# Heads 6 and 7 of a batch exponentiated between its first and second eviction of turned probabilities

## The chip, the core and the metric

The kernel runs on one core of one Trainium2 chip, in float32 with some operands in split float32, float16 or bfloat16. The metric is device time in microseconds (us) of one execution, lower being better; the value quoted is the median of several executions. One more execution was taken with the hardware profiler, and all durations below come from it. Engines are named as in the profile: PE is TensorE, DVE is VectorE, ACT is ScalarE, POOL is GpSimd, SP is SyncE.

## The reference, cut to what matters

Eight sequences ("batches", B = 8) of T = 128 tokens and 256 features go through two residual blocks. The first is a linear layer with a low-rank adapter, a state-space mixer of 32 heads and an output projection; it fills the first 360 us or so and the change does not touch it. The second, per batch, is windowed attention against a paged cache and a two-layer network with ternary weights:

```python
scores = jnp.einsum('bghtd,bgsd->bghts', qg, k_all) * SCALE
scores = jnp.where(allowed[:, None, None, :, :], scores, -jnp.inf)
p = jax.nn.softmax(scores, axis=-1)
o = jnp.einsum('bghts,bgsd->bghtd', p, v_all).reshape(Bx, H, Tx, HD)
...
h = _bitlinear(x, w1)
h = jax.nn.gelu(h, approximate=False)
out = _bitlinear(h, w2)
```

There are 8 query heads of 32 features, 4 groups of keys, and each token sees 128 earlier keys, which lie in a window of 256 columns.

## The kernel before, in words

Every engine has its own hand-written instruction list, and semaphores tie the lists together; no scheduler decides anything. The list of an engine is executed in order, so an instruction that waits holds up all that stand behind it on that engine.

The second block works batch by batch, n = 0 to 7, as a software pipeline over all engines. For batch n:

- PE: `scores` (L1728) makes the scores of 8 heads in PSUM banks 1 to 4. `masked` on DVE (L1302) adds the mask, writes each head's 128 x 256 scores to `nwt[:, n % 2]` and keeps the row maximum `nb`.
- ACT: `exps` (L828) exponentiates the 8 heads in place, one 128x256 instruction per head.
- PE: `probabilities` (L1765) turns (transposes) the exponentials, two heads at a time. Such a quarter q = 0 to 3 is four 128x128 transposes into PSUM bank 5 (q even) or 6 (q odd). It waits until the exps of heads 2q and 2q + 1 are done, and, except at the start, until the eviction that used the same bank last is done (semaphore `s_pte`): quarter 2 waits for eviction 0, quarter 3 for eviction 1.
- ACT: `probabilities_out` (L845) evicts quarter q from its bank to `tr`, one 128x512 copy each. These are the four evictions of turned probabilities.
- PE: `weighted` (L1827) multiplies `tr` with the values and with ones (for the row sums) after eviction 3. DVE's `weights_out` (L1344 to L1353) divides. PE's `attention_out` (L1773) is the output projection of attention.
- The network follows one to three batches behind: `ffn_input` (L1749), `hidden` (L1784), the Gelu on ACT (L873), the quantisation on DVE (L1317 to L1327), `rounded` (L1796) and `ffn_output` (L1845) on PE.

PE's own list around the change, per batch n: `scores(n+1)`, `ffn_output(n-3)`, `attention_out(n-1)`, quarters 0 and 1, `rounded(n-2)`, quarter 2, `ffn_input(n-1)`, quarter 3, `keys(n+2)`, `hidden(n-1)`, `weighted(n)`. The pieces of the network that would have a negative index are absent, so batch 1 has neither `rounded` nor `ffn_output`, and batch 2 has no `ffn_output`; both of these stand ahead of or between the quarters in batches 3 to 6. Batch 7 has no `scores` and no `keys`.

ACT's own list, per batch n (L857 to L881): the four evictions; a load of the Gelu table together with a dummy activation (L859, absent in batch 0); `keys_out(n+2)` (L837), a copy; the Gelu of batch n-1 (L873); then `exps(n+1)`, ahead of whose first instruction the table of the exponential is loaded (also shown as L828).

In the words below, an eviction k is the eviction of quarter k, and a period is the time from one load of the Gelu table to the next.

Of the kernel before, what the change touches and what calls it, by code (L numbers as in the profile page):

```python
# [26 lines left out]
B, T, DM = 8, 128, 256  # L27
# [13 lines left out]
AH, AG, HD = 8, 4, 32  # L41
# [54 lines left out]
def build(nc, d, out):  # L96
    ctx = ExitStack()
    with ctx:
# [6 lines left out]
        def sems(names):  # L105
            return [sem("s_" + name) for name in names.split()]
# [102 lines left out]
        s_kt, s_kte, s_sc, s_max, s_nb, s_exp = sems("kt kte sc max nb exp")  # L209
# [430 lines left out]
        def _(act):  # L640
# [176 lines left out]
            query_roots(QL + 2)  # L817
            query_roots(QL + 3)

            def exps(n):  # L820

                s = n % 2
                act.wait_ge(s_nb, n + 2 if n else 1)
                for h in range(AH):
                    if n == 0 and h == AH // 2:
                        act.wait_ge(s_nb, 2)
                    sl = slice(h * NKEY, (h + 1) * NKEY)
                    nc.scalar.activation(nwt[:, s, sl], nwt[:, s, sl], ACT.Exp, bias=nb[:, s, h:h + 1],  # L828
                                         scale=SM_SCALE).then_inc(s_exp, 1)

            def keys_out(n):

                act.wait_ge(s_kt, n + 1)
                if n >= 2:
                    act.wait_ge(s_sc, 4 * n - 4)
                w = 2 * P if n < 2 else 4 * P
                nc.scalar.copy(kq[:, n % 2, 0:w], bank[:, 0, 0:w]).then_inc(s_kte, 1)  # L837

            def probabilities_out(n, q0, q1):

                for q in range(q0, q1):
                    act.wait_ge(s_pt, 4 * n + q + 1)
                    if n >= 2:
                        act.wait_ge(s_pv, n - 1)
                    nc.scalar.copy(tr[:, n % 2, q * 512:(q + 1) * 512], bank[:, 5 + q % 2, :]).then_inc(s_pte, 1)  # L845
# [6 lines left out]
            keys_out(0)  # L852
            keys_out(1)
            exps(0)
            for n in range(B + 1):
                if n < B:
                    probabilities_out(n, 0, 4)  # L857
                    if n:
                        nc.scalar.activation(std[:, 0:1], ones[:, 0:1], ACT.Gelu)  # L859
                else:  # L860
                    act.wait_ge(s_xt, B)
                    act.wait_ge(s_h, B - 2)
                    nc.scalar.activation(xqT[:, (B - 1) % 2, :, :].rearrange("p k n -> p (k n)"), bank[:, 7, 0:P].bitcast(F16),
                                         ACT.Identity, bias=magic[:, 2:3]).then_inc(s_xte, 1)
                if n + 2 < B:
                    keys_out(n + 2)
                if n:
                    m = n - 1
                    if m >= 2:
                        act.wait_ge(s_gq, m - 1)  # L870
                    if m < B - 1:
                        act.wait_ge(s_h, m + 1)
                        nc.scalar.activation(hid[:, m % 2, :], bank[:, 5:7, :].rearrange("p a n -> p (a n)"),  # L873
                                             ACT.Gelu, scale=back[:, 0, m:m + 1]).then_inc(s_gelu, 1)
                    else:
                        for c in range(2):
                            act.wait_ge(s_h, m + 1 + c)
                            nc.scalar.activation(hid[:, m % 2, c * 512:(c + 1) * 512], bank[:, 5 + c, :],
                                                 ACT.Gelu, scale=back[:, 0, m:m + 1]).then_inc(s_gelu, 1)
                if n + 1 < B:  # L880
                    exps(n + 1)  # L881
            act.wait_ge(s_gt, B - 1)
            act.wait_ge(s_f, B - 3)
            high_halves(B - 2)
# [1066 lines left out]
```

## Time and profile before

| | us |
|---|---|
| median of 3 executions | 476.25 (475.9 to 476.81) |
| the profiled execution's own time | 474.31 |
| its span, first to last instruction | 472.5 |
| PE busy | 445.5 (94% of the span) |
| DVE busy | 346.5 (73%) |
| ACT busy | 240.9 (51%) |
| POOL busy | 137.2 (29%) |

The profiled execution is 1.94 us faster than the median, and 1.81 us of its time lie outside the span. The shares are averages over the whole program, whose two blocks have different limits: what holds for the second block has to be read from its own stretch, about 382 to 457 us.

### The profile page before, as it was taken

What the parts mean: (1) busy time and instruction counts of PE and PEld (TensorE: products, weight loads), DVE (VectorE), ACT (ScalarE), POOL (GpSimd) and SP (SyncE); (2) the same over time, 40 slices, a digit from 0 to 9 for tenths busy, and PEclk for the clock granted to TensorE, in tenths of its full rate; (3) what the DMA queues carried; (4) which work ended last, traced back from release to release, by engine and by line L of the source; (5) the groups of instructions that cost most, each with busy time, mean ns of one, the idle gap of its engine ahead of it and who ended that gap; (6) DMA issues with size and microseconds to landing.
All of it is one profiled execution on the core that took longest, in us unless ns stands there. A gap on an engine that the chain in (4) does not pass through costs nothing.

```text
span 472.5 us, 9606 instructions
## 1 busy us (share of the span) xinstructions
PE 445.5 (94%) x3490; PEld 362.0 (77%) x3490; DVE 346.5 (73%) x722; ACT 240.9 (51%) x450; POOL 137.2 (29%) x150
## 2 busy tenths in 40 slices
PE   6999999999999999999999999989999888888874
PEld 2579889889889889889789788878888555565552
DVE  1498794995976877967958947964564867899966
ACT  1363554454444534634535534324236468999972
POOL 1774522412502403303303100627431387000000
PEclk9999999999999999999999999999999999999999
DMA  6646334323423521432333100621100111000000
GB/s 230 250 122 219 110 104 89 85 93 89 105 83 78 133 77 57 133 89 79 104 97 75 44 1 1 252 108 34 57 22 13 47 35 51 8 12 23 15 12 33
DMA packets 27050, 38.63 MB, mean 82 GB/s; under 512 B 3013, under 2 KB 22985, under 8 KB 26640
## 3 DMA queue, kind: packets, MB, share of 16 engines
q1 hardware_dynamic: 25616, 35.98, 25.5%
q0 software_dynamic: 1408, 2.33, 1.9%
q8 instruction: 14, 0.23, 0.2%
q14 instruction: 12, 0.10, 0.1%
HBM read 36.96 MB, written 2.23 MB: 83 GB/s over the span
## 4 chain that ended last, share of the span: by engine, by line
PE 79%; ACT 11%; DVE 5%; issue 3%; DMA 1%; POOL 0%; SPq 0%; DVEq 0%; ACTq 0%
PE bank L1608 9%; PE bank L1527 7%; PE bank L1507 7%; PE bank L1575 7%; PE bank L1509 6%; PE bank L1510 6%; PE bank L1542 5%; ACT nwt L828 3%; PE bank L1556 3%; PE bank L1555 3%; PE bank L1554 3%; PE bank L1543 3%; PE bank L1544 3%; PE bank L1566 3%; PE bank L1765 2%
## 5 line engine op out<-in xcount | busy, mean ns | idle before, releaser
L987 DVE TENSOR_TENSOR_SCAN dec<-dec,con 128x1024 f32<-128x1024 f32 x32 | 76.2, 2380 | 1.2 <-DMA dec<-dec_scratch 1.2
L659 ACT COPY bcT<-bank 128x512 f32<-128x512 f32 x64 | 37.6, 588 | 48.8 <-PE bank L1510 48.7
L1608 PE MATMUL bank<-woutT,y_T 128*128 128x257 f32 x256 | 58.0, 380 | 0.0
L696 ACT ACTIVATE sz<-bank 128x512 f32<-128x512 f32 x32 | 19.1, 598 | 73.8 <-PE bank L1544 70.4
L1013 DVE TENSOR_TENSOR gT<-bank,dec 128x512 f32<-128x512 f32 x64 | 40.8, 680 | 21.0 <-PE bank L1527 20.6
L1608 PEld LDWEIGHTS bank<-woutT,y_T 128*128 128x128 f32 x256 | 47.8, 190 | 6.4
L1507 PE MATMUL bank<-h0hi,wbc_hi 128*128 128x512 f32 x128 | 52.5, 410 | 0.0
L1509 PE MATMUL bank<-h0lo,wbc_hi 128*128 128x512 f32 x128 | 50.1, 392 | 0.0
L1510 PE MATMUL bank<-h0hi,wbc_lo 128*128 128x512 f32 x128 | 49.9, 390 | 0.0
L1025 DVE TENSOR_TENSOR ysum<-bank,xd 128x512 f32<-128x512 f32 x32 | 22.1, 690 | 32.2 <-PE bank L1575 22.1
L551 POOL TENSOR_SCALAR woutT<-woutT,gam 128x256 f32<-128x256 f32 x16 | 14.8, 925 | 103.8 <-PE bank L1575 103.8
L1542 PE MATMUL bank<-h0hi,wxz_hi 128*128 128x256 f32 x128 | 39.4, 308 | 0.0
L1527 PE MATMUL bank<-bcT 64*128 64x128 f32 x512 | 37.2, 285 | 0.0
L1554 PE MATMUL bank<-wxz_hi,h0hi 128*128 128x256 f32 x128 | 36.2, 283 | 0.0
L1555 PE MATMUL bank<-wxz_lo,h0hi 128*128 128x256 f32 x128 | 36.2, 283 | 0.0
L1556 PE MATMUL bank<-wxz_hi,h0lo 128*128 128x256 f32 x128 | 36.2, 283 | 0.0
L1527 PEld LDWEIGHTS bank<-bcT 64*128 64x128 f32 x512 | 31.1, 187 | 6.6 <-issue 5.6
L1544 PE MATMUL bank<-h0hi,wxz_lo 128*128 128x256 f32 x128 | 36.1, 282 | 0.0
L1543 PE MATMUL bank<-h0lo,wxz_hi 128*128 128x256 f32 x128 | 36.1, 282 | 0.0
L1575 PE MATMUL bank<-gT,x_sb 128*64 128x128 f32 x512 | 35.0, 279 | 0.1
L1575 PEld LDWEIGHTS bank<-gT,x_sb 128*64 128x64 f32 x512 | 27.3, 136 | 5.5 <-issue 5.2
L1507 PEld LDWEIGHTS bank<-h0hi,wbc_hi 128*128 128x128 f32 x128 | 24.0, 187 | 9.6 <-ACT bcT L659 2.8
(268 smaller groups left out, 1005.7 us busy)
## 6 DMA issues: line engine op xcount, KB each, us to landing
dec<-dec_scratch SPq DMA_DIRECT2D x32, 512.0 KB, 5.1
wbc<-in_wbc SPq DMA_DIRECT2D x8, 512.0 KB, 6.2
wxz<-in_wxz SPq DMA_DIRECT2D x8, 512.0 KB, 3.5
woutT<-in_woutT SPq DMA_DIRECT2D x1, 2080.0 KB, 11.8
nwt<-in_w SPq DMA_DIRECT2D x2, 1024.0 KB, 8.7
x<-in_x SPq DMA_DIRECT2D x2, 512.0 KB, 4.8
newkv_scratch<-kvrow SPq DMA_DIRECT2D x8, 128.0 KB, 1.7
out_x<-y_T SPq DMA_DIRECT2D x8, 128.0 KB, 1.7
```

Of the source, the lines that this page charges most:

```text
L987: nc.vector.tensor_tensor_scan(of, of, eye, 0.0, ALU.mult, ALU.add).then_inc(s_scan, 1)
L1507: nc.tensor.matmul(bank[:, u % 2, :], wbc_hi[:, k, ms], h0hi[:, k, sl], start=k == 0, stop=False)
L1509: nc.tensor.matmul(bank[:, u % 2, :], wbc_hi[:, k, ms], h0lo[:, k, sl], start=False, stop=False)
L1510: last = nc.tensor.matmul(bank[:, u % 2, :], wbc_lo[:, k, ms], h0hi[:, k, sl], start=False, stop=k == KD - 1)
L1527: last = nc.tensor.matmul(bank[:, 2 + 2 * s + e, b * PT + i * T:b * PT + (i + 1) * T], bcT[rows, i, ts], bcT[rows, 2 + i, ts], start=True, ...
L1542: nc.tensor.matmul(to, wxz_hi[:, k, zs], h0hi[:, k, pair], start=k == 0, stop=False)
L1543: nc.tensor.matmul(to, wxz_hi[:, k, zs], h0lo[:, k, pair], start=False, stop=False)
L1554: nc.tensor.matmul(to, h0hi[:, k, ts], wxz_hi[:, k, 0:GW], start=k == 0, stop=False)
L1555: nc.tensor.matmul(to, h0hi[:, k, ts], wxz_lo[:, k, 0:GW], start=False, stop=False)
L1556: last = nc.tensor.matmul(to, h0lo[:, k, ts], wxz_hi[:, k, 0:GW], start=False, stop=k == KD - 1)
L1575: last = nc.tensor.matmul(bank[e * HP:(e + 1) * HP, 6, i * PT + b * T:i * PT + (b + 1) * T], x_sb[:, s, b * GW + h * HP:b * GW + (h + 1) * ...
L1608: last = nc.tensor.matmul(bank[:, 4 + n % 2, 0:DM + 1], y_T[:, c, n * T:(n + 1) * T], woutT[:, c, 0:DM + 1], start=c == 0, stop=c == FT - 1)
```

## The change

In batches 1 to 6 the exps of the batch are issued in two parts. Those of heads 0 to 5 stay where they were, behind the Gelu of the preceding turn of the loop. Those of heads 6 and 7 are issued after eviction 0 of the same batch and ahead of eviction 1. Batches 0 and 7 keep all eight exps in one piece. Every other engine's list is the same, and so are all waits.

```diff
-            def exps(n):
+            def exps(n, h0=0, h1=AH):
 
                 s = n % 2
-                act.wait_ge(s_nb, n + 2 if n else 1)
-                for h in range(AH):
+                if h0 == 0:
+                    act.wait_ge(s_nb, n + 2 if n else 1)
+                for h in range(h0, h1):
...
             exps(0)
             for n in range(B + 1):
                 if n < B:
-                    probabilities_out(n, 0, 4)
+                    probabilities_out(n, 0, 1)
+                    if 0 < n < B - 1:
+                        exps(n, AH - 2, AH)
+                    probabilities_out(n, 1, 4)
...
                 if n + 1 < B:
-                    exps(n + 1)
+                    exps(n + 1, 0, AH - 2 if n + 1 < B - 1 else AH)
```

The first place is ACT's list in batches 1 and 2. Before, from the copy of the keys of batch 2 to the evictions of batch 2:

```order
L837 COPY kq<-bank 128x512 [waits s_sc,s_kt]
L828 ACTIVATE nwt<-nwt,nb 128x256 [waits s_nb]
L828 ACTIVATE nwt<-nwt,nb 128x256 x7
L845 COPY y_T<-bank 128x512 [waits s_pt] x4
L859 ACT_TABLE_LOAD
L859 ACTIVATE std<-ones 128x1
L837 COPY kq<-bank 128x512 [waits s_sc,s_kt]
L873 ACTIVATE y_T<-bank,back 128x1024 [waits s_h]
L828 ACT_TABLE_LOAD
L828 ACTIVATE nwt<-nwt,nb 128x256 [waits s_nb]
L828 ACTIVATE nwt<-nwt,nb 128x256 x7
L845 COPY y_T<-bank 128x512 [waits s_pv,s_pt] x4
```

The same stretch with the change, one batch and the start of the next (`y_T` is the memory that holds `tr`; lines of the changed kernel are 1 to 4 higher):

```order
L829 ACTIVATE nwt<-nwt,nb 128x256 x5
L846 COPY y_T<-bank 128x512 [waits s_pt]
L829 ACTIVATE nwt<-nwt,nb 128x256 x2
L846 COPY y_T<-bank 128x512 [waits s_pt] x3
L863 ACT_TABLE_LOAD
L863 ACTIVATE std<-ones 128x1
L838 COPY kq<-bank 128x512 [waits s_sc,s_kt]
L877 ACTIVATE y_T<-bank,back 128x1024 [waits s_h]
L829 ACT_TABLE_LOAD
L829 ACTIVATE nwt<-nwt,nb 128x256 [waits s_nb]
L829 ACTIVATE nwt<-nwt,nb 128x256 x5
L846 COPY y_T<-bank 128x512 [waits s_pv,s_pt]
```

Two exps of each batch moved behind one copy that waits for `s_pt`, and three copies now stand behind those exps. No table load was added between exp and copy or copy and exp.

The second place is PE's list from the end of one turn of the loop to quarter 2 of the next (here batch 3), before:

```order
L1728 MATMUL bank<-kq 128x256 [waits s_max,s_kte]
L1728 MATMUL bank<-kq 128x256 [waits s_max] x3
L1728 MATMUL bank<-kq 128x256 x4
L1845 MATMUL bank<-sqs,y_T 128x256 [waits s_o,s_gte]
L1845 MATMUL bank<-sqs,y_T 128x256 x7
L1773 MATMUL bank<-woT,y_T 128x256 [waits s_o]
L1773 MATMUL bank<-woT,y_T 128x256
L1765 MATMUL bank<-con,nwt 128x128 [waits s_gelu,s_pte,s_exp]
L1765 MATMUL bank<-con,nwt 128x128 x3
L1765 MATMUL bank<-con,nwt 128x128 [waits s_pte,s_exp]
L1765 MATMUL bank<-con,nwt 128x128 x3
```

The same stretch of PE with the change:

```order
L1732 MATMUL bank<-kq 128x256 [waits s_max,s_kte]
L1732 MATMUL bank<-kq 128x256 [waits s_max] x3
L1732 MATMUL bank<-kq 128x256 x4
L1849 MATMUL bank<-sqs,y_T 128x256 [waits s_o,s_gte]
L1849 MATMUL bank<-sqs,y_T 128x256 x7
L1777 MATMUL bank<-woT,y_T 128x256 [waits s_o]
L1777 MATMUL bank<-woT,y_T 128x256
L1769 MATMUL bank<-con,nwt 128x128 [waits s_gelu,s_pte,s_exp]
L1769 MATMUL bank<-con,nwt 128x128 x3
L1769 MATMUL bank<-con,nwt 128x128 [waits s_pte,s_exp]
L1769 MATMUL bank<-con,nwt 128x128 x3
```

Nothing moved there: quarters 0 and 1 still stand behind the output of the network of batch n-3 and the attention output of batch n-1, both of which wait for DVE (`s_o`).

## Rows read from the trace of the kernel before

**Rows 1.** Chain of waits, 370 us to the end: its sum by line.

```profile
by line: ACT nwt L828 15.3%; issue 11.9%; PE bank L1765 8.7%; PE bank L1692 6.7%; ACT y_T L845 6.6%; ACT L828 6.2%; ACT y_T L873 6.0%; ACT L859 6.0%; PE bank L1827 5.6%; PE bank L1784 2.6%; PE bank L1845 2.4%; ACT kq L837 2.3%; PE bank L177
```

**Rows 2.** Busy us of each engine in two stretches; then PEclk, DMA share, GB/s.

```profile
426.00:436.00 10.00, 8.81 (x94) 6.18 (x94) 9.13 (x35) 9.62 (x18) 0.00 (x0) 1.00 0.05 16
...
446.00:456.00 10.00, 7.23 (x74) 5.00 (x74) 8.95 (x34) 9.53 (x17) 0.00 (x0) 1.00 0.04 14
```

**Rows 3.** Timeline of ACT, batch 4: start us, duration us, what, [idle before].

```profile
416.11 1.28 ACT L859 ACT_TABLE_LOAD   x1
...
422.82 0.50 ACT L828 ACTIVATE nwt<-nwt,nb 128x256 f32<-128x256 f32 x1
...
423.21 0.50 ACT L828 ACTIVATE nwt<-nwt,nb 128x256 f32<-128x256 f32 x1
423.62 0.57 ACT L845 COPY y_T<-bank 128x512 f32<-128x512 f32 x1
...
424.08 0.58 ACT L845 COPY y_T<-bank 128x512 f32<-128x512 f32 x1
...
424.99 1.14 ACT L845 COPY y_T<-bank 128x512 f32<-128x512 f32 x2 [0.33 <-PE bank L1765]
426.15 1.28 ACT L859 ACT_TABLE_LOAD   x1
```

**Rows 4.** Timeline of DVE and PE in the same batch.

```profile
420.39 0.42 DVE L1353 TENSOR_TENSOR y_T<-bank,y_T 128x256 f32<-128x256 f32 x1
...
420.92 1.03 PE L1845 MATMUL bank<-sqs,y_T 128*128 128x256 bf16 x8 [0.72 <-issue]
...
422.65 1.04 PE L1765 MATMUL bank<-con,nwt 128*128 128x128 f32 x8
...
423.52 0.61 PE L1796 MATMUL bank<-ident,y_T 128*128 128x128 f16 x8
...
424.33 0.63 PE L1765 MATMUL bank<-con,nwt 128*128 128x128 f32 x4 [0.19 <-ACT y_T L845]
...
424.90 0.60 PE L1765 MATMUL bank<-con,nwt 128*128 128x128 f32 x4
```

**Rows 5.** Timeline of ACT and PE, batch 7.

```profile
446.23 1.28 ACT L859 ACT_TABLE_LOAD   x1
...
451.04 1.03 PE L1845 MATMUL bank<-sqs,y_T 128*128 128x256 bf16 x8 [1.79 <-issue]
...
452.77 1.04 PE L1765 MATMUL bank<-con,nwt 128*128 128x128 f32 x8
...
453.41 1.07 ACT L845 COPY y_T<-bank 128x512 f32<-128x512 f32 x2
```

**Rows 6.** Timeline of PE and ACT, batch 1.

```profile
392.84 1.04 PE L1765 MATMUL bank<-con,nwt 128*128 128x128 f32 x8
...
393.48 1.07 ACT L845 COPY y_T<-bank 128x512 f32<-128x512 f32 x2 [1.67 <-PE bank L1765]
...
393.96 0.59 ACT L845 COPY y_T<-bank 128x512 f32<-128x512 f32 x1
...
394.78 0.60 PE L1765 MATMUL bank<-con,nwt 128*128 128x128 f32 x4
...
396.03 1.28 ACT L859 ACT_TABLE_LOAD   x1
```

**Rows 7.** Timeline of PE and ACT, batch 2.

```profile
401.76 1.04 PE L1765 MATMUL bank<-con,nwt 128*128 128x128 f32 x8
...
403.15 0.62 PE L1796 MATMUL bank<-ident,y_T 128*128 128x128 f16 x8 [0.36 <-DVE y_T L1327]
...
403.54 1.04 ACT L845 COPY y_T<-bank 128x512 f32<-128x512 f32 x2
...
406.07 1.28 ACT L859 ACT_TABLE_LOAD   x1
```

**Rows 8.** Timeline of ACT where a 128x512 copy stands ahead of an exp.

```profile
388.03 0.60 ACT L837 COPY kq<-bank 128x512 f32<-128x512 f32 x1
388.51 0.53 ACT L828 ACTIVATE nwt<-nwt,nb 128x256 f32<-128x256 f32 x1
```

## The prediction

> **What bounds the kernel now.** I first read the sum of the chain of waits over the second block [rows 1]. ACT's exps, table loads, evictions and Gelu lead it; PE's turning of probabilities (L1765) is the largest piece that is not ACT's. So in this block, unlike in the whole program, ACT sets the time. The busy times by stretch say the same: from 426 to 436 us ACT is busy 9.62 of 10 us, PE 8.81, DVE 9.13 [rows 2].
>
> Then I read one period on ACT's timeline [rows 3]. Gelu table loads start at 416.11 and 426.15: 10.04 us per batch. The reader is to see three things. The exps of heads 6 and 7 start at 422.82 and 423.21, and eviction 0 at 423.62, so the two hold ACT for 0.80 us. Eviction 1 starts 0.46 us after eviction 0. Ahead of eviction 2 ACT idles 0.33 us: that is the hole into which one would like to put work.
>
> The same batch on PE [rows 4] explains the hole. Quarter 2 can only be turned once eviction 0 has emptied its bank: it starts at 424.33, 0.71 us after eviction 0 started. Quarter 3 needs bank 6, emptied by eviction 1; it starts at 424.90, 0.82 us after eviction 1 started, and the next Gelu table load comes 1.25 us after that (426.15).
>
> Last I asked how early PE could be with quarter 0. PE starts quarters 0 and 1 at 422.65, behind `ffn_output` and `attention_out`, which began at 420.92 after DVE's division (420.39 + 0.42 = 420.81) [rows 4]. None of these waits for an exp of this batch. The whole way starts with the end of eviction 3 of the batch before, which releases `hidden` and `weighted`. In batch 7, where ACT has no copy of keys and its exps end earlier, eviction 0 follows this way alone: table load 446.23, quarter 0 at 452.77, eviction 0 at 453.41, thus 7.18 us after the table load and 0.64 us after PE's start [rows 5]. In batch 4 it is 423.62 - 416.11 = 7.51 us; PE's start stands at 422.65 - 416.11 = 6.54 us, in batch 7 also at 6.54 us. So ACT has only 0.33 us of slack to win there.
>
> **The change, part by part.** Nothing is added or removed: 6 batches x 2 exps of 0.80 us in all per batch are moved. No DMA is moved and no queue but ACT's is passed; the order shown ahead says that no table load appears.
>
> (a) *Eviction 0 comes earlier where ACT held it up.* In batches 3 to 6 ACT could issue it 0.80 us earlier, 6.71 us after the table load, but quarter 0 is ready only at 7.18 us. The gain is 0.33 us; for the other 0.47 us ACT waits, and exps 6 and 7, as well as three evictions, are queued behind that wait. In batch 2, without `ffn_output`, PE starts at 401.76 and quarter 0 could be evicted 0.64 us later, at 402.40, while eviction 0 ran at 403.54 [rows 7]: the whole 0.80 us is gained (402.74). In batch 1 ACT already idled 1.67 us ahead of eviction 0, at 393.48, 0.64 us after PE's start [rows 6]: nothing is gained.
>
> (b) *Eviction 1 comes later after eviction 0*, by 0.80 us, in all six batches. A switch from copy to exp costs no extra that I can find: an exp starts 0.48 us after a copy of the same size [rows 8], a copy after a copy 0.46 us [rows 3]; exp to copy takes 0.41 us. I take 0 for the switches; the ends are 0 and 0.02 us per batch by rows 8, and below nothing is excluded since the engine runs in order.
>
> (c) *From eviction 1 to the end of the batch nothing gets shorter, except a little.* The hole was a wait for bank 5; the new order gives that bank time, but bank 6 is emptied 0.80 us later, and quarter 3 follows it. So the wait for a bank moves from eviction 2 to eviction 3. Quarter 3 started 0.82 us after eviction 1 because `ffn_input` stood ahead of it; quarter 2 shows that 0.71 us suffice after an eviction's start [rows 4]. `ffn_input` will now be over in time, so I credit 0.11 us per batch (bounds 0 and 0.11). In batch 1 the corresponding spacing is 394.78 - 393.96 = 0.82 us and the first spacing 0.48 us [rows 6].
>
> Sums, by the start of the next Gelu table load:
>
> - batches 3 to 6: -0.33 + 0.80 - 0.11 = +0.36 us each; a period of about 10.40 instead of 10.04 us; four of them, +1.44 us.
> - batch 2: -0.80 + 0.80 - 0.11 = -0.11 us. `rounded` (403.15 to 403.77) lies between quarters 1 and 2 [rows 7], but eviction 2 is not due before 402.74 + 0.46 + 0.80 + 0.46 = 404.46, so it is hidden; if it were not, the end 0 holds instead of -0.11.
> - batch 1: 0 + 0.80 - 0.11 = +0.69 us.
> - batches 0 and 7 and the end: 0. Batch 7 follows eviction 3 of batch 6 as before.
>
> What waits for ACT elsewhere is covered: `keys_out` sits behind a 1.28 us table load, and `masked` of batch n+1 needs only the turned quarters of batch n-1. Total: 1.44 - 0.11 + 0.69 = **+2.0 us**. The profiled execution (474.31 us, span 472.5) would come to 476.3; it stands 1.94 us below the median, so against the median 476.25 I forecast 478.3 us, 0.4% slower. Changes within 0.2% (0.95 us) are about what a measurement of this kernel cannot tell from none.
>
> The Trainium skill, Perfetto Trace Analysis, section Optimization Strategy, advises to find the gaps on the engine that binds and to see which semaphore ends them. By filling that gap alone the sum would be the faster rival's below. The trace agrees that there is a repeating gap of 0.33 us on ACT, but it also shows a second release of the same kind behind it.
>
> **Rivals.**
>
> *Faster: the hole is truly filled.* If quarter 3 needed not wait for eviction 1 (if it could be turned as soon as PE is free), batches 2 to 6 would each lose the 0.33 us hole, and batch 1 would pay 0.80 - 0.33 = 0.47: 5 x -0.33 + 0.47 = -1.2 us, 475.1 us. It decides where the time from the start of eviction 1 to the next table load, now 426.15 - 424.08 = 2.07 us [rows 3], falls by 0.33 us and eviction 0 does come 0.80 us earlier. For it: the hole recurs in every batch. Against it: the wait in `probabilities`, and only two banks. Chance 0.06. The Trainium skill's section named above is the advice behind this case.
>
> *No change: PE is not the limit of eviction 0.* If quarter 0 were ready 6.71 us after the table load in batches 3 to 6 too, they would cost what batch 2 does: 0.69 - 5 x 0.11 = +0.1 us, 476.4 us. For it: PE idles 0.72 us ahead of `ffn_output`, so its work is not packed. Against it: that idle time ends on DVE's division, and two batches with different work on ACT both show 6.54 us. Chance 0.12.
>
> *Much slower: eviction 0 gains nothing anywhere.* If PE's way grew with ACT's, each of batches 2 to 6 would pay 0.69 like batch 1: 6 x 0.69 = +4.1 us, 480.4 us. For it: PE's way to quarter 0 itself begins at ACT's eviction 3, so the two are tied. Against it: batch 7, where ACT was free earlier and eviction 0 came earlier too, at 7.18 us. PE's clock is no way into this case by the rows: it stays at 1.00, the 2.4 GHz level, through a gap of 1.79 us [rows 2, 5], and the new gaps are shorter. Chance 0.06.
>
> *The forecast*, +2.0 us: 0.76. Its own bounds: without the credit for `ffn_input` +2.7, with 0.02 per switch +2.1, and with PE's way 0.1 us shorter in four batches +1.6. That the change does not do what it says is excluded by the order.
>
> **Numbers.** The predicted time is the forecast's, 478.3 us. The range reaches from the no-change case at 476.4 up to the forecast's upper bound with the spread of medians, 479.4, and holds 0.88; leaving out the no-change case would hold only 0.76. Slower by over 0.2%: 0.76 + 0.06 = 0.82; within 0.2%: 0.12; faster: 0.06.
>
> **What would show it.** On ACT in batches 3 to 6: an idle time of about 0.47 us ahead of eviction 0, none ahead of eviction 2, and about 0.3 us ahead of eviction 3; eviction 0 at 7.18 us after the table load; quarter 3 at 0.71 us after eviction 1's start; a period of about 10.40 us. In batch 1 eviction 0 stays where it was and the next table load is 0.7 us later; batch 2 keeps its period within 0.1 us. I would be wrong if eviction 0 came at about 6.7 us, if no idle time stood ahead of eviction 3, or if a table load appeared among the evictions.

## The result and the profile after

The changed kernel takes 479.1 us (median of 7 executions, 478.29 to 480.18) against 475.92 us for the kernel before, measured beside it. The ratio is 1.007, 95% interval 1.0048 to 1.0092, that is +2.3 to +4.4 us. Slower was forecast and the time lies in the range, but the forecast +2.0 us (ratio 1.0042) lies below the interval: a part of the cost was missing.

The profiled execution has a span of 478.4 us against 472.5. ACT's timeline of the batch that answers to [rows 3], here from 419.18 on:

```profile
419.18 1.28 ACT L863 ACT_TABLE_LOAD   x1
...
423.48 2.50 ACT L829 ACTIVATE nwt<-nwt,nb 128x256 f32<-128x256 f32 x6
426.36 0.59 ACT L846 COPY y_T<-bank 128x512 f32<-128x512 f32 x1 [0.38 <-PE bank L1769]
426.84 0.91 ACT L829 ACTIVATE nwt<-nwt,nb 128x256 f32<-128x256 f32 x2
427.65 1.06 ACT L846 COPY y_T<-bank 128x512 f32<-128x512 f32 x2
429.03 0.59 ACT L846 COPY y_T<-bank 128x512 f32<-128x512 f32 x1 [0.32 <-PE bank L1769]
429.63 1.28 ACT L863 ACT_TABLE_LOAD   x1
```

Where one hole of 0.33 us stood ahead of eviction 2 there are now two: 0.38 us ahead of eviction 0 and 0.32 us ahead of eviction 3. Eviction 0 comes 426.36 - 419.18 = 7.18 us after the table load, the time of batch 7 in [rows 5]. PE's timeline of the same batch answers to [rows 4]:

```profile
425.72 1.04 PE L1769 MATMUL bank<-con,nwt 128*128 128x128 f32 x8
426.59 0.61 PE L1800 MATMUL bank<-ident,y_T 128*128 128x128 f16 x8
427.09 0.63 PE L1769 MATMUL bank<-con,nwt 128*128 128x128 f32 x4
427.60 0.29 PE L1753 MATMUL bank<-ident,y_T 128*128 128x128 f16 x2
428.37 0.63 PE L1769 MATMUL bank<-con,nwt 128*128 128x128 f32 x4 [0.48 <-ACT y_T L846]
```

PE starts quarter 0 at 6.54 us as before. Quarter 3 (428.37) now waits on PE for eviction 1, 0.72 us after that eviction's start at 427.65. The period is 429.63 - 419.18 = 10.45 us. The changed batches, read from one Gelu table load to the next (in batch 1 from eviction 0 to the load):

| | batch 1 | batch 2 | batches 3 to 6 |
|---|---|---|---|
| before | 2.55 | 10.04 | 10.04, 10.04, 10.04, 10.04 |
| changed | 3.27 | 9.97 | 10.51, 10.45, 10.47, 10.46 |
| forecast | +0.69 | -0.11 | +0.36 each |
| measured | +0.72 | -0.07 | +1.73 together |

Together +2.38 us, of a span that grew by 5.9. The other 3.5 us (395.43 - 393.48 = 1.95 and 18.05 - 16.48 = 1.57, both read below) stand in two stretches where nothing was changed. The table of busy times by stretch shows them (columns as in [rows 2], PEclk is third from the end):

```profile
384.00:390.00 6.00, 6.00 (x30) 4.54 (x26) 4.14 (x22) 3.77 (x8) 5.10 (x7) 0.50 0.15 49
426.00:436.00 10.00, 8.25 (x92) 5.81 (x92) 8.62 (x35) 9.27 (x17) 0.00 (x0) 1.00 0.05 16
...
470.00:475.00 5.00, 3.79 (x23) 2.90 (x23) 2.98 (x10) 1.80 (x2) 0.00 (x0) 0.50 0.00 0
```

From 384 to 390 us and from 470 to 475 us TensorE was granted 0.50, its 1.2 GHz level; in the middle 1.00, 2.4 GHz. The first stretch is batch 0, ahead of every changed instruction: eviction 0 of batch 1 comes at 395.43 instead of 393.48. The second is after batch 7: from the last Gelu table load to the end it took 478.4 - 460.35 = 18.05 us instead of 472.5 - 456.02 = 16.48.

The page's chain of waits over the whole program, before and after, by engine:

```profile
PE 79%; ACT 11%; DVE 5%; issue 3%; DMA 1%; POOL 0%; SPq 0%; DVEq 0%; ACTq 0%
```

```profile
PE 85%; DVE 6%; ACT 4%; issue 3%; DMA 1%; POOL 0%; SPq 0%; DVEq 0%; ACTq 0%
```

ACT's share went from 11% to 4% with the same work on it. This fits a loop through PE and DVE that has taken over, but the share does not show it: in the run below in which PE's way is made shorter and eviction 0 waits for ACT again, ACT's share is 3%. What limits eviction 0 is shown by that run's timeline.

### The profile page after: what moved, and what is told of

It is laid out like the page before. It is cut to its first block, busy times and chain, and to the rows that moved or that the text cites. A ratio compares the mean times of both kernels' runs of the same rounds, so it can differ in the third digit from the quotient of the medians.

```text
span 478.4 us, 9599 instructions
## 1 busy us (share of the span) xinstructions
PE 449.6 (94%) x3483; PEld 365.7 (76%) x3490; DVE 346.3 (72%) x722; ACT 241.5 (50%) x450; POOL 138.7 (29%) x150
## 4 chain that ended last, share of the span: by engine, by line
PE 85%; DVE 6%; ACT 4%; issue 3%; DMA 1%; POOL 0%; SPq 0%; DVEq 0%; ACTq 0%
PE bank L1612 9%; PE bank L1531 7%; PE bank L1511 7%; PE bank L1579 6%; PE bank L1513 6%; PE bank L1514 6%; PE bank L1546 5%; PE bank L1560 3%; PE bank L1559 3%; PE bank L1558 3%; PE bank L1547 3%; PE bank L1548 3%; PE bank L1831 3%; PE bank L1570 3%; PE bank L1769 2%
```

## The experiments

Each executed kernel comes with its mean granted clock over the span. Times at equal clock below are medians of the executions with that mean clock. "The kernel before" is always the one measured in the same job.

**Both kernels again.** No edit.

> The kernel before, once more, for its granted clocks over several executions. The changed kernel's profile shows two stretches at the lower clock level (382 to 390 us and the last 13 us) that cost about 1.9 and 1.6 us against the profile of before; the profile of before shows none. Theory A, the stretches are chance and fall on either kernel: this run shows mean clocks below 1.00 in about as many executions as the changed kernel, and 475.9 us. Theory B, they belong to the change: clocks of 1.00 in nearly all executions here.

> The changed kernel once more. By its periods the moved exps cost 0.72 - 0.07 + 1.73 = 2.4 us; clock stretches come on top. Theory A: ratio about 1.005 where as many executions are at full clock as in the kernel before. Theory B: ratio about 1.007 and clocks of 0.987 to 0.993 in every execution.

The kernel before: 476.14 us, ratio 0.9999 (0.9977 to 1.0020). Only one of its 12 executions had clock 1.00; six had 0.996. The low stretches are therefore no property of the changed kernel, and its profile before happened to be one of the rare clean executions. In a profile with clock 0.993 the kernel before shows both stretches too:

```profile
384.00:388.00 4.00, 4.00 (x25) 2.81 (x25) 3.97 (x24) 3.40 (x8) 3.45 (x4) 0.74 0.13 37
388.00:392.00 4.00, 4.00 (x53) 2.83 (x55) 1.38 (x8) 3.50 (x8) 3.48 (x5) 0.83 0.14 45
...
462.00:466.00 4.00, 1.54 (x8) 0.55 (x6) 3.43 (x11) 0.47 (x1) 0.00 (x0) 0.81 0.00 0
466.00:470.00 4.00, 2.79 (x20) 1.53 (x18) 2.78 (x8) 2.49 (x4) 0.00 (x0) 0.77 0.10 33
```

The changed kernel: 478.79 us, ratio 1.0052 (1.0034 to 1.0071), with 0.993 in 8 of 12 executions and 1.00 in one. Theory B falls, since the clock is rarely clean in the kernel before either; theory A falls short, since it is not low equally often: 0.996 or more in 2 of these 12 executions against 23 of 35 of the kernel before. The ratio alone decides nothing, since its interval holds the 1.005 of theory A and the 1.007 of theory B.

**Batch 1 left whole.**

```diff
-                    if 0 < n < B - 1:
+                    if 1 < n < B - 1:
                         exps(n, AH - 2, AH)
...
-                    exps(n + 1, 0, AH - 2 if n + 1 < B - 1 else AH)
+                    exps(n + 1, 0, AH - 2 if 1 < n + 1 < B - 1 else AH)
```

> The change without its split in batch 1. If batch 1 costs its 0.7 us because eviction 0 waited for PE anyway: eviction 0 to the next Gelu table load takes 2.55 us in batch 1 again instead of 3.27, batches 2 to 6 keep their periods of 9.97 and 10.46 us, and the sum is +1.7 us on the kernel before at equal clock. The rival, that batch 1 only looked slower because of the low clock just ahead of it: 3.27 us stays, or goes by itself.

Ratio 1.0045 (1.0026 to 1.0065). From eviction 0 of batch 1 to the next table load it is 397.47 - 394.91 = 2.56 us, and the later periods are 9.96, 10.51, 10.46, 10.45 and 10.46. The 0.7 us belong to the split of batch 1, not to the clock ahead of it, which was low in this profile too (0.66 from 384 to 388 us). In time, at clock 0.993, it is 477.81 against 475.85 us (4 and 2 executions), that is 2.0 where 1.7 was expected.

**The split in batch 1 alone.**

```diff
-                    if 0 < n < B - 1:
+                    if n == 1:
                         exps(n, AH - 2, AH)
...
-                    exps(n + 1, 0, AH - 2 if n + 1 < B - 1 else AH)
+                    exps(n + 1, 0, AH - 2 if n + 1 == 1 else AH)
```

> The split in batch 1 alone. Theory: eviction 0 of batch 1 to the next Gelu table load takes 3.27 us instead of 2.55, everything after is as before, +0.7 us at equal clock. The rival, that the later batches absorb it: less than 0.3 us.

The stretch takes 398.04 - 394.76 = 3.28 us and all later periods are 10.04, so nothing absorbs it. The medians alone would not show it: 476.3 against 476.05 us, ratio 0.9989 (0.9969 to 1.0009), because 5 of the 12 executions happened to be at clock 1.00 against 3 of 35. At equal clock it is slower: 475.36 against 474.20 us at 1.00, 476.56 against 475.59 at 0.996. That is about 1 us; the profile's 0.73 is the cleaner measure.

**PE's way made shorter, in the changed kernel and in the kernel before.** In both, `ffn_output` of batches 0 to 3, which stands ahead of quarter 0 in batches 3 to 6, does one chunk of 8. What the kernel leaves out is the rest of the network output of these batches, so its result is incomplete.

```diff
-                for c in range(c0, c1):
+                for c in range(c0, c1 if m >= 4 else 1):
...
-                                            start=c == 0, stop=c == FFT - 1)
+                                            start=c == 0, stop=c == FFT - 1 or m < 4)
```

> The change, with ffn_output of batches 0 to 3 cut from 8 chunks to 1, so that PE's way to quarter 0 is about 0.76 us shorter in batches 3 to 6; the network output of these batches is left incomplete. Theory (PE's way limits eviction 0): eviction 0 comes 6.7 us after the Gelu table load instead of 7.18, now held by ACT; periods fall from 10.46 to about 9.98 us, under the 10.04 of the kernel before, and about 1.9 us go in all. The rival, that the turn of the order on ACT itself costs the time (switches between exp and copy, or DVE): periods stay at 10.4 us or more.

> The kernel before, with ffn_output of batches 0 to 3 cut from 8 chunks to 1 as in the run on the change (the network output of these batches is left incomplete). Theory: here ACT holds eviction 0 at 7.51 us after the table load and PE's earlier arrival buys nothing; periods stay at 10.04 us and the time within 0.3 us of the kernel before at equal clock. The rival, that the cut itself saves time whatever the order: periods fall by up to 0.76 us.

In the changed kernel the periods of batches 3 to 6 fall from 10.46 to 9.97 us. ACT's timeline of batch 3:

```profile
414.88 0.56 ACT L846 COPY y_T<-bank 128x512 f32<-128x512 f32 x1
...
415.34 0.91 ACT L829 ACTIVATE nwt<-nwt,nb 128x256 f32<-128x256 f32 x2
...
416.15 1.05 ACT L846 COPY y_T<-bank 128x512 f32<-128x512 f32 x2
...
417.53 0.59 ACT L846 COPY y_T<-bank 128x512 f32<-128x512 f32 x1 [0.33 <-PE bank L1769]
```

The hole ahead of eviction 0 (414.88, 6.71 us after the load at 408.17) is gone; that ahead of eviction 3 stays. In the kernel before, the same cut leaves every period at 10.04 us and the time at ratio 0.9996 (0.9974 to 1.0017). So the cut saves 0.49 us per batch only where PE's way was the limit, and it was made the limit by the change. The rival named ahead of these runs, that the new order on ACT itself costs the time, falls: the order is the same and the periods are 9.97 us. The changed kernel so cut has ratio 1.0013 (0.9994 to 1.0031).

**One exp, one place later.** Head 7 alone, behind eviction 1, in batches 2 to 6.

```diff
-                    probabilities_out(n, 0, 1)
-                    if 0 < n < B - 1:
-                        exps(n, AH - 2, AH)
-                    probabilities_out(n, 1, 4)
+                    probabilities_out(n, 0, 2)
+                    if 1 < n < B - 1:
+                        exps(n, AH - 1, AH)
+                    probabilities_out(n, 2, 4)
...
-                    exps(n + 1, 0, AH - 2 if n + 1 < B - 1 else AH)
+                    exps(n + 1, 0, AH - 1 if 1 < n + 1 < B - 1 else AH)
```

> Only head 7's exp is moved, in batches 2 to 6, and behind eviction 1 instead of eviction 0. Theory (bank 6 must be emptied early, ACT has 0.33 us to win ahead of eviction 0, the hole ahead of eviction 2 takes one exp of 0.40): eviction 0 at 7.18, eviction 1 at 7.64, the exp at 8.10, eviction 2 at 8.55, quarter 3 started when the exp is done at about 8.64, next table load at 9.9 us; batches 3 to 6 take 9.91 instead of 10.04 us and batch 2 about 9.85: 0.7 us less than the kernel before. The rival, that any exp among the evictions costs more than the hole gives: periods of 10.04 us or more.

Timeline of ACT and PE in batch 4:

```profile
423.88 0.59 ACT L846 COPY y_T<-bank 128x512 f32<-128x512 f32 x1
...
424.36 0.52 ACT L829 ACTIVATE nwt<-nwt,nb 128x256 f32<-128x256 f32 x1
...
424.79 0.59 ACT L846 COPY y_T<-bank 128x512 f32<-128x512 f32 x1
...
424.93 0.66 PE L1769 MATMUL bank<-con,nwt 128*128 128x128 f32 x4
...
425.62 0.58 ACT L846 COPY y_T<-bank 128x512 f32<-128x512 f32 x1 [0.24 <-PE bank L1769]
426.23 1.28 ACT L863 ACT_TABLE_LOAD   x1
```

The hole ahead of eviction 2 is filled, but quarter 3 then waits for the exp that filled it (424.93, 0.05 us after its end), and a hole of 0.24 us opens ahead of eviction 3. Periods are 9.92 in batch 2, then 10.06 and three of 10.01: 0.19 us less than before in all, where 0.7 was expected. The ratio is 1.0002 (0.9981 to 1.0024): no gain.

**When the end comes.** What remained was the clock.

> The kernel before with two more 512-column filler matmuls on PE ahead of the first keys, about 1.7 us, and nothing else. The changed kernel lost more to stretches of low clock than the kernel before (mean clock 0.996 or more in 2 of 19 executions, against 30 of 47). Theory C, it is when the last batches fall that decides: this run shifts them by as much as the change does and loses the clock as often, 0.993 as the usual value, and is slower by 1.7 us plus about 1. Theory D, it is PE's thinner work within the batches of the changed kernel: this run keeps 0.996 as the usual value and is slower by 1.7 us alone.

The edit is two more calls `awake(512)` ahead of the first keys. The median is 477.02 us, ratio 1.0027 (1.0006 to 1.0048); at clock 1.00 it is 476.38 against 474.20 us, so the shift was about 2 us. The usual clock became 0.993 (7 of 12), as theory C has it, but the median rose by 1.0 us only, less than either theory expected. In its profile the stretch from 384 to 392 us stands at 1.00: the added filler is work of PE just ahead of the first low stretch, and a second thing was changed by it. So this run decides nothing by itself.

The delay was therefore put on ACT, in batch 4, behind the first low stretch (the second run has six such copies and one of 1024 columns):

```diff
                     probabilities_out(n, 0, 4)
+                    if n == 4:
+                        for j in range(4):
+                            spare = (x1h, x1l)[j // 3][:, 2 * (j % 3):2 * (j % 3) + 2, :, :]
+                            nc.scalar.copy(spare.rearrange("p a k n -> p (a k n)"), con[:, 0:512])
```

> The kernel before with four 128x512 copies to unused memory on ACT after batch 4's evictions, about 1.9 us, so that only what follows comes later. Theory C (it is when the last batches fall in time that decides how often the clock is low there): the usual mean clock moves from 0.996 to 0.993 or less, and the median rises by 1.9 us plus up to 1. Theory D (PE's thinner work in the changed batches): 0.996 stays usual, +1.9 us.

> The same with about 3.7 us. Theory C: the usual mean clock changes again, in either direction, since the last batches come later still. Theory D: 0.996 stays usual, +3.7 us.

> The changed kernel a third time, for more executions by granted clock. The moved exps cost 1.8 to 2.0 us in executions of equal mean clock (474.4 against 476.2 at 1.00), and the median rises by about 3 us because 0.993 is usual for the one and 0.996 for the other; if the difference in clock was chance of the first jobs, the median rises by 2 us here.

The first run has one period of 428.19 - 416.09 = 12.10 us instead of 10.04, all others as before. It took 478.45 us against 475.85, ratio 1.0070 (1.0046 to 1.0094): 2.6 us for a delay of 2.06. Its profile:

```profile
384.00:388.00 4.00, 3.55 (x30) 2.67 (x30) 3.96 (x23) 3.67 (x9) 3.30 (x5) 1.00 0.12 34
...
466.00:470.00 4.00, 2.78 (x21) 1.66 (x19) 2.94 (x9) 2.27 (x3) 0.00 (x0) 0.58 0.10 33
470.00:475.00 5.00, 3.18 (x18) 2.08 (x16) 1.39 (x3) 0.69 (x1) 0.00 (x0) 0.65 0.16 52
```

The longer one has a period of 14.09 us (and one of 11.04 at a lower clock, seen in no other run: PE idled 3.05 us, up to 434.18, and was granted 0.50 from 434 to 440 us) and took 480.51 us, ratio 1.0094 (1.0064 to 1.0124): 4.7 us for 4.05. The changed kernel a third time: 478.66 us, ratio 1.0062 (1.0036 to 1.0089). That is +2.8 us, so the lower clocks of the first two times were not chance of the first measurements. All executions with their clocks, by how much later the end of batch 7 comes:

| kernel | later by, us | executions | of these at mean clock 0.996 or more |
|---|---|---|---|
| before | 0 | 98 | 58 |
| `ffn_output` cut, on the kernel before | 0 | 12 | 7 |
| `ffn_output` cut, on the change | 0.4 | 12 | 6 |
| one exp behind eviction 1 | -0.2 | 12 | 4 |
| split in batch 1 alone | 0.7 | 12 | 8 |
| batch 1 left whole | 1.7 | 12 | 0 |
| the change | 2.4 | 27 | 3 |
| filler on PE | 1.8 | 12 | 3 |
| ACT delayed | 2.1 | 9 | 1 |
| ACT delayed | 4.1 | 6 | 1 |

(The shifts are sums over the periods, batch 1 counted from its eviction 0; that of the filler is the first Gelu table load, 397.80 - 396.03, in two profiles with a clock of 1.00 up to there.) Kernels whose last batches come within 0.7 us of the old time reach 0.996 in 83 of 146 executions, those 1.7 us or more later in 8 of 66. Thinner work on PE in batches 3 to 6 does not do it: the two kernels with the cut `ffn_output` have less for PE there and keep the old clocks. A delay without any thinning of the batches but the one pause does. So theory C is borne out against theory D, with 2 of 15 delayed executions at 0.996 or more against 10 of 16 of the kernel before beside them.

These counts are of mean clocks, and a mean does not say where the clock was low. Both profiles below have the mean 0.996. The first, of the shorter `ffn_output` on the change, is low only from 384 us on; the second, of one exp behind eviction 1, only near the end:

```profile
384.00:388.00 4.00, 4.00 (x23) 3.01 (x23) 3.97 (x22) 3.29 (x8) 3.38 (x4) 0.66 0.14 37
466.00:470.00 4.00, 2.18 (x24) 1.33 (x22) 2.71 (x9) 2.49 (x4) 0.00 (x0) 1.00 0.12 37
```

```profile
384.00:388.00 4.00, 3.62 (x31) 2.81 (x30) 3.97 (x23) 3.67 (x9) 3.31 (x5) 1.00 0.15 37
462.00:466.00 4.00, 2.64 (x13) 1.37 (x14) 2.63 (x9) 1.59 (x3) 0.00 (x0) 0.67 0.10 33
```

That the added low clock of the later kernels stands in the end is shown for the delay alone: it lies behind the first low stretch, and the profile with the shorter delay is at 1.00 there and low only in the end. For the change it is inferred from this and from the profiles: the end is low in all seven profiles of kernels whose last batches come 1.7 us or more later, and in four of the six others (of the other two, one is at 1.00 to the end and one up to 474 of its 474.3 us).

## Why the prediction came out as it did

- **Part (a), eviction 0, held.** 7.18 us in batches 4 and 6, 7.19 in batch 5 and 7.23 in batch 3, as read from batch 7. The idle time ahead of it is 0.38 us, and 0.42 in batch 3, instead of 0.47, since the 0.47 was counted from exp starts 0.40 us apart while the last exp lasts 0.50 us. In batch 2 ACT is the limit and the 0.80 us are gained; in batch 1 nothing is. The pair with the shorter `ffn_output` shows that it is PE's way and not something in ACT's new order: with that way shortened, the periods are 9.97 us like that of batch 2, which is the case of the "no change" rival.
- **Part (b), the exps between evictions 0 and 1, was slightly under-sized.** Eviction 1 comes 1.29 us after eviction 0 instead of 1.26: the copy that had waited takes 0.59 us and the exp starts 0.48 us after it.
- **Part (c), the wait that moves from bank 5 to bank 6, held.** 0.72 us from eviction 1 to quarter 3 (0.71 forecast) and a hole of 0.32 us ahead of eviction 3. The periods are 10.45 to 10.51 instead of 10.40, which in batches 3 to 6 makes 0.29 of the 0.4 us by which the batches, +2.38 instead of +2.0 us, were undersized. The "faster" rival rested on quarter 3 not being held up; it is, on PE, for 0.48 us per batch.
- **What failed is the term "batches 0 and 7 and the end: 0"**, with the sentence that the clock was no way into a larger cost because the rows showed 1.00 through a gap of 1.79 us. Those rows are of one execution, and such ones are rare (12 of 98); in the run with the longer delay PE idled for 3.05 us, and its granted clock did fall to 0.50. Over all executions of the table above the medians are 478.93 us (27 of the changed kernel) and 475.99 (98), +2.9 us.
- **The moved exps are +2.4 us of this.** The periods sum to +2.38, +2.37 and +2.36 us in the three profiles of the changed kernel, where 2.0 was forecast. At equal mean clock the difference is 1.9 us at 1.00 (one changed execution, 476.20 against 474.28), 1.9 at 0.996 (two), 2.7 at 0.993 (17), 3.2 at 0.989 (two) and 2.1 at 0.986 (four). Such groups are small and mix the places of the low clock, so the periods are the better measure.
- **About 0.6 us is the clock at the end.** From the last Gelu table load to the end the profile before takes 16.48 us. With a mean clock of 0.993 it is 474.5 - 457.41 = 17.09 us in the kernel before and 477.1 - 460.04 = 17.06 and 477.2 - 460.06 = 17.14 in the changed one, so a low stretch costs about 0.6 us there. As an estimate, 2.4 + 0.6 = 3.0 us, near the +2.9 of the medians, if the usual execution of the kernel before (0.996, 475.83 us) is low in the first place alone. Its time speaks for that. In the first place the low clock costs 394.87 - 393.48 = 1.39 us, read at eviction 0 of batch 1 in the profiles of the kernel before at 0.993 and at 1.00, and 474.28 + 1.39 = 475.67 us, while the end alone would give 474.9. No such execution was profiled. The delay of 2.06 us on ACT, with no exp moved, costs 2.6 us: the same kind of addition.

What stays open: why a shift of 1.7 us or more brings low clock into the last batches so often, and why the first stretch comes in some executions and not in others. The 1.9 us at clock 1.00 rest on a single execution of the changed kernel, and the 12 of the kernel before at that clock reach from 473.83 to 474.56 us, so one execution does not separate 1.9 from 2.4.

## What to carry to other kernels

A repeating hole on the engine that binds need not be free room. Here it ended on a release, and the work that filled it delayed the next release of the same kind. Before moving work into a hole of a two-bank rotation, write down when each bank is emptied and who waits for it, and find out how early the other side could be; a period where the engine happens to be free earlier (here batch 7) tells that. When a difference of some tenths of a per cent matters, compare executions of equal granted clock, and ask of a clean profile how typical its clock is. An equal mean is not yet an equal case, since the place of the low stretch sets its price.

The Trainium skill, Perfetto Trace Analysis, section Optimization Strategy, goes on after finding the gaps to making their dependencies start sooner or complete faster. The trace agrees here: filling the 0.33 us hole gave no shorter time in two orders (the periods fell by 0.19 us in all in the second), and shortening what stood ahead of quarter 0 took 0.49 us off each period once that was the limit.

## What the hardware showed that was not expected

- Mean granted clocks take few values over a span of 475 us: 1.00, 0.996, 0.993, 0.989 and 0.986 hold nearly all executions, and from one to the next the median time of the kernel before grows by 0.3 to 1.6 us (474.28, 475.83, 476.11, 476.75, 478.13 us). The same mean can stand for different places: 0.993 is low in both places in the second profile of the changed kernel and in the end alone in that of the shorter delay.
- One low stretch cost about 1.4 us ahead of batch 1 and about 0.6 us in the last batches, both read from the profile of the kernel before with mean 0.993 against that at 1.00.
- PE stayed at 1.00 through a gap of 1.79 us in batch 7 of the profile before, and was granted 0.50 right behind a gap of 3.05 us in the run with the longer delay.
- In the profiled stretch at 0.50 from 384 to 390 us, PE's 16 transposes of batch 0 spanned 3.82 us, where the profile before has 1.09 and 1.11 us for eight each.
- Busy shares do not tell which engine to relieve. From 426 to 436 us ACT was busy 9.62 of 10 us before and 9.27 after, DVE 9.13 and 8.62, PE 8.81 and 8.25, all three less busy in the slower kernel, whose same work is spread over periods of 10.46 instead of 10.04 us.
